# The end of a fused decoder layer: a new order of the last pair, the layer norms and the FFN passes

### Which function is being tuned?

```python
x = x + mamba(layernorm(x))        # 128 heads of 64, 8 groups; gated, group-normed, projected out to 512
x = x + xattn(layernorm(x), ctx)   # q1, q2 = fake_quant(...); q1 @ q2
x = x + ffn(layernorm(x))

def fake_quant(x, scale, zp):
    q = clip(round(x / scale + zp), 0, 255)
    return (q - zp) * scale

def ffn(x, W, b, A, Bmat, LiMEs):
    H = x @ W.T + b
    z = x @ A                                    # rank 32
    anchors = arange(1, T, 2)                    # every second token
    H_slice = H[:, anchors, :8]
    delta_slice = z[:, anchors] @ LiMEs.T        # 8 experts
    H_scale, d_scale = max(|H_slice|), max(|delta_slice|)      # over all anchors
    probs = softmax(0.5 * H_slice / H_scale + 0.5 * delta_slice / d_scale)
    mask = sigmoid((probs - second_largest(probs)) / 0.5)
    w = probs * mask;  w = w / (sum(w) + 1e-9)
    p_mix = repeat(w, 2) @ LiMEs                 # one weight row for two tokens
    return H + (z * p_mix) @ Bmat * 0.5
```

### Which lines change?

- The column products of both context halves run ahead of the last scan, the second half of the projection of the last two pairs is issued tile by tile, and the sums of squares come before the last pair's passes. The last pair's high and low halves get memory of their own.
- The context row is built as one matmul with two rows (a low part and a rest, times a vector of -1) in place of two matmuls with one row each.
- GpSimd normalises tiles 0 to 2 as x * r + (-mean * r), VectorE tile 3; before it was (x - mean) * r, GpSimd tiles 0 and 1.
- The gate matmul is done for the anchors (odd tokens) first, for the even tokens later. The maxima are spread by two matmuls with a broadcast column and the identity.
- FFN passes stand in other places of TensorE's stream, 25 of the 50 filling matmuls are gone, and ScalarE takes the two exponentials ahead of the copies of the even half.

```diff
@@ GpSimd
             def norm(t):
-                eng.wait_ge(ln_root, TT + t + 1)
-                eng.tensor_scalar(normed[:, t, :], acc[:, t, :], mv[:, t, 0:1], lnr[:, 1, t:t + 1],
-                                  ALU.subtract, ALU.mult).then_inc(ln_out, 1)
+                eng.wait_ge(ln_shift, t + 1)
+                eng.tensor_scalar(normed[:, t, :], acc[:, t, :], lnr[:, 1, t:t + 1], shiftn[:, t:t + 1],
+                                  ALU.mult, ALU.add).then_inc(ln_out, 1)
...
-            root(0, 0)
-            root(0, 1)
-            eng.wait_ge(c_hi, 2)
-            eng.tensor_tensor(row_lo[:, 1, :], ctxsum[0:1, 1, :], row_hi[:, 1, :].bitcast(f32),
-                              ALU.subtract).then_inc(c_lo_pool, 1)
-            root(0, 2)
-            root(0, 3)
-            for t in range(2):
+            two_rows(0)
+            root(0, 0)
+            two_rows(1)
+            for t in range(1, TT):
+                root(0, t)
+            for t in range(TT - 1):
                 root(1, t)
                 norm(t)
-            root(1, 2)
-            root(1, 3)
+            root(1, TT - 1)
@@ ScalarE
-            def gate_copy(t):
+            def anchor_copy(t):
                 eng.wait_ge(g_mm, t + 1)
-                eng.activation(zh[:, t * P:(t + 1) * P], ps_out[0:GATE, t, 0:P], ACT.Copy).then_inc(g_copy, 1)
+                eng.activation(halves[:, t, :, 1], ps_out[0:GATE, t, 0:P // 2], ACT.Copy).then_inc(g_copy, 1)
+            def other_copy(t):
+                eng.wait_ge(g_other, t + 1)
+                eng.activation(halves[0:RANK, t, :, 0], ps_out[0:RANK, t, P // 2:P], ACT.Copy).then_inc(z_copy, 1)
...
             eng.activation(ffn_small[:, 6], ffn_small[:, 5], ACT.Exp, scale=-2.0).then_inc(mix_act, 1)
+            for t in range(TT):
+                other_copy(t)
@@ VectorE
+            def norm_offset(t):
+                eng.wait_ge(ln_root, TT + t + 1)
+                eng.scalar_tensor_tensor(out=shiftn[:, t:t + 1], in0=mv[:, t, 0:1], scalar=-1.0,
+                                         in1=lnr[:, 1, t:t + 1], op0=ALU.mult, op1=ALU.mult).then_inc(ln_shift, 1)
...
+            whole(0)
             moments(0, 2)
             offset(1)
             spread(0, 2)
-            whole(0)
             last_group(3)
+            whole(1)
             moments(0, 3)
             offset(2)
             spread(0, 3)
-            whole(1)
+            cross(0)
             whole(2)
             offset(3)
-            cross(0)
+            second(0)
+            cross(1)
             whole(3)
-            cross(1)
+            norm_offset(0)
+            second(1)
             cross(2)
+            norm_offset(1)
+            second(2)
             cross(3)
-            norm(2)
+            norm_offset(2)
+            second(3)
             norm(3)
@@ TensorE
             column_products(0)
+            eng.wait_ge(dve_hiddt, PAIRS)
+            column_products(1)
+            scan_heads(PAIRS, 0)
...
             column_of_squares(0, sqacc)
-            scan_heads(PAIRS, 0)
-            project_out(PAIRS, GROUPS, 0, (1, 2, 3))
+            project_out(PAIRS, GROUPS, 0, (1,))
...
             last_two(1)
-            eng.wait_ge(dve_hiddt, PAIRS)
-            column_products(1)
-            project_out(PAIRS + 1, GROUPS, 1, (2,))
-            last_two(2)
-            project_out(PAIRS + 1, GROUPS, 1, (3,))
-            last_two(3)
+            for t in (2, 3):
+                project_out(PAIRS, GROUPS, 0, (t,))
+                project_out(PAIRS + 1, GROUPS, 1, (t,))
+                last_two(t)
...
-                mm(work[t][:], onesr[:], row_hi[:, b, :], start=True, stop=False)
-                mm(work[t][:], onesr[:], row_lo[:, b, :], start=False, stop=False)
+                mm(work[t][:], minus[:], row_two[:, b, :], start=True, stop=False)
...
-            keep_up(work[3], 2 * FILL)
-            context_row(0)
             keep_up(work[3], FILL)
             turn_rounded(0)
+            context_row(0)
             context_row(1)
             keep_up(work[3], FILL)
             cross(0)
             turn_rounded(1)
             context_row(2)
+            keep_up(work[3], FILL // 2)
+            cross(1)
             turn_rounded(2)
-            keep_up(work[3], FILL)
-            cross(1)
             context_row(3)
+            cross(2)
             turn_rounded(3)
-            cross(2)
+            turn_normed(0)
             cross(3)
-            turn_normed(0)
+            anchor_columns(0)
             turn_normed(1)
-            gate_columns(0)
             ffn(0, (0,))
+            anchor_columns(1)
             turn_normed(2)
-            gate_columns(1)
+            ffn(0, (1,))
             turn_normed(3)
-            gate_columns(2)
-            gate_columns(3)
+            anchor_columns(2)
+            anchor_columns(3)
+            ffn(1, (0,))
...
-            ffn(0, (1,))
+            ffn(0, (2,))
             eng.wait_ge(mix_dve, MIX_ABS)
-            tr(ps_out[0:2, 2, D // 2:D // 2 + P], ffn_one[:, 0, 0:2]).then_inc(mix_pe, 1)
-            ffn(0, (2,))
-            eng.wait_ge(mix_dve, MIX_SCALES)
-            mm(ps_out[:, 3, D // 2:D // 2 + 2], onesf[:], ffn_one[0:2, 4, 0:2], start=True, stop=True).then_inc(mix_pe, 1)
-            ffn(1)
-            ffn(2, (0, 1))
+            for n in range(2):
+                done = mm(ps_out[:, 3, (2 + n) * P:(3 + n) * P], ffn_one[:, 0, n:n + 1].broadcast_to([P, P]), ident[:],
+                          start=True, stop=True)
+            done.then_inc(mix_pe, 1)
+            ffn(1, (1, 2))
+            eng.wait_ge(mix_dve, MIX_LOGITS)
+            for t in range(TT):
+                other_columns(t)
+            ffn(2, (0,))
...
-            ffn(2, (2,))
+            ffn(2, (1, 2))
```

More of the change, by code:

```diff
@@ L108, in build @@
         bmat_sb = sb("bmat_sb", [RANK, D])
-        onesr = sb("onesr", [1, P], f32r)
+        minus = sb("minus", [2, P], f32r)
         ctx_first = sb("ctx_first", [P, D], bf16)
@@ L116, in build @@
         shiftq = sb("shiftq", [P, TT])
+        shiftn = sb("shiftn", [P, TT])
         biasb = sb("biasb", [P, D])
@@ L135, in build @@
         zh = v[0:GATE, :]
+        halves = zh.rearrange("r (t a two) -> r t a two", t=TT, two=2)
         zp = conv[0:RANK, :]
@@ L138, in build @@
         bmat = bmat_sb[:]
-        row_hi = win_hi[0:1, 0, :].rearrange("p (b d) -> p b d", b=B)
-        row_lo = win_hi[0:1, 1, :].rearrange("p (b d) -> p b d", b=B)
+        row_low = win_hi[0:2, 0, :].rearrange("p (b d) -> p b d", b=B)
+        row_two = win_hi[0:2, 1, :].rearrange("p (b d) -> p b d", b=B)
+        y_last_hi, y_last_lo = win_lo[:, 1, 0:T], win_lo[:, 1, T:2 * T]
         zst = y_hi[0:3 * RANK + 2, 0, :]
@@ L196, in build @@
         q_shift, q_scaled, q_whole = sem("q_shift"), sem("q_scaled"), sem("q_whole")
-        c_hi, c_lo, c_lo_pool = sem("c_hi"), sem("c_lo"), sem("c_lo_pool")
+        c_low, c_two, c_minus = sem("c_low"), sem("c_two"), sem("c_minus")
         dve_sq, ln_last, n_full, n_lo_pool = sem("dve_sq"), sem("ln_last"), sem("n_full"), sem("n_lo_pool")
+        ln_shift = sem("ln_shift")
         q_tr, q_copy = sem("q_tr"), sem("q_copy")
         x_mm, x_add, n_tr, n_hi, n_lo = sem("x_mm"), sem("x_add"), sem("n_tr"), sem("n_hi"), sem("n_lo")
+        g_other, z_copy = sem("g_other"), sem("z_copy")
         g_mm, g_copy, bias_row = sem("g_mm"), sem("g_copy"), sem("bias_row")
@@ L464, in n_lower, with two_rows @@
                                   ALU.subtract).then_inc(n_lo_pool, 1)
-            root(0, 0)
-            root(0, 1)
-            eng.wait_ge(c_hi, 2)
-            eng.tensor_tensor(row_lo[:, 1, :], ctxsum[0:1, 1, :], row_hi[:, 1, :].bitcast(f32),
-                              ALU.subtract).then_inc(c_lo_pool, 1)
-            root(0, 2)
-            root(0, 3)
-            for t in range(2):
+            def two_rows(b):
+                eng.wait_ge(c_low, b + 1)
+                eng.tensor_tensor(row_two[:, b, :], row_low[:, b, :].bitcast(f32), ctxsum[0:2, b, :],
+                                  ALU.subtract).then_inc(c_two, 1)
+            two_rows(0)
+            root(0, 0)
+            two_rows(1)
+            for t in range(1, TT):
+                root(0, t)
+            for t in range(TT - 1):
                 root(1, t)
                 norm(t)
-            root(1, 2)
-            root(1, 3)
+            root(1, TT - 1)
             n_lower(2)
@@ L657, in column_sums, with low_row @@
                 eng.wait_ge(act_exp, PAIRS)
-                eng.activation(ctxsum[0:1, b, :], work[1 + 2 * b][0:1, :], ACT.Identity, bias=qcon[0:1, 3:4],
-                               scale=qcon[0:1, 0:1]).then_inc(c_sum, 1)
+                eng.activation(ctxsum[0:2, b, :], work[1 + 2 * b][0:2, :], ACT.Identity, bias=qcon[0:2, 3:4],
+                               scale=qcon[0:2, 0:1]).then_inc(c_sum, 1)
+            def low_row(b):
                 eng.wait_ge(c_sum, b + 1)
```

(109 more changed lines are left out.)

3 lines of the change are left out of this document (1 added, 2 removed).

### What did one profiled run look like?

How to read it: one execution, slowest core, us unless ns; L and a number is a source line. 1 busy time by engine, 2 the same in 40 slices (tenths; PEclk the granted TensorE clock), 3 DMA queues, 4 the chain that set the end, 5 groups by cost and what they waited for, 6 DMA issues and landing times.

```text
span 789.7 us, 13488 instructions
## 1 busy us (share of the span) xinstructions
PE 774.6 (98%) x4275; PEld 611.2 (77%) x4275; DVE 636.4 (81%) x753; ACT 596.5 (76%) x1055; POOL 696.3 (88%) x553
## 2 busy tenths in 40 slices
PE   8989899999999999999999999999999999999997
PEld 7767677877887777877787777877787778877765
DVE  6888787888879886889779886888778778798875
ACT  5799677788778877788678877787687877788552
POOL 6689999899889998899889998999899998899551
PEclk9999999999999999999999999999999999999999
DMA  8356243344254433444243324434343333431001
GB/s 327 119 159 209 91 135 101 128 135 133 67 160 133 133 111 115 133 131 127 74 160 127 116 99 131 135 113 129 109 133 116 122 123 100 136 114 66 1 2 54
DMA packets 58028, 94.94 MB, mean 120 GB/s; under 512 B 13168, under 2 KB 46064, under 8 KB 58000
## 3 DMA queue, kind: packets, MB, share of 16 engines
q1 hardware_dynamic: 57712, 94.06, 37.6%
q10 hardware_dynamic: 288, 0.52, 0.2%
HBM read 93.26 MB, written 1.31 MB: 120 GB/s over the span
## 4 chain that ended last, share of the span: by engine, by line
PE 90%; POOL 4%; DVE 3%; ACT 2%; issue 1%; DMA 0%; DVEq 0%; POOLq 0%; ACTq 0%
PE ps_z L1222 25%; PE ps_out L1357 21%; PE ps_h L1222 21%; PE ps_y L1344 11%; PE ps_t L1195 4%; POOL win_lo L305 1%; PE ps_out L1195 1%; PE ps_t L1367 1%; DVE conv L814 1%; DMA acc<-in_x 0%; POOL csx L343 0%; POOL wout_lo L310 0%; POOL win_hi L296 0%; PE ps_h L1330 0%; PE ps_t L1330 0%
## 5 line engine op out<-in xcount | busy, mean ns | idle before, releaser
L305 POOL TENSOR_TENSOR win_lo<-w_raw,win_hi 128x1024 fp32r<-128x1024 f32 x64 | 182.0, 2843 | 9.7 <-DMA csx<-cs_rows 4.7
L604 ACT ACTIVATE decay<-csx,cs_own 128x256 f32<-128x256 f32 (+1 forms) x512 | 184.4, 443 | 0.8
L814 DVE SCALAR_TENSOR_TENSOR conv<-ps_h,par,conv 128x510 f32<-128x510 f32 (+2 forms) x192 | 142.9, 744 | 20.0 <-ACT conv L533 15.4
L604 ACT ACT_TABLE_LOAD x63 | 80.8, 1283 | 90.0 <-PE ps_y L1344 82.0
L899 DVE TENSOR_TENSOR decay<-decay,cbm 128x1536 f32<-128x1536 f32 x64 | 145.5, 2273 | 0.3 <-ACT decay L604 0.3
L343 POOL TENSOR_SCALAR_AFFINE_SELECT csx<-csx 128x512 f32<-128x512 f32 x128 | 109.3, 877 | 2.5 <-DMA csx<-cs_rows 2.5
L958 DVE SCALAR_TENSOR_TENSOR v<-hidT,par,ps_y 128x512 f32<-128x512 f32 x64 | 47.8, 747 | 78.3 <-PE ps_y L1344 78.2
L1357 PE MATMUL ps_out<-wout_hi,y_hi 128*128 128x512 f32 x252 | 100.3, 398 | 0.0
L1344 PE MATMUL ps_y<-decay,hid_dt 128*64 128x256 f32 (+1 forms) x1024 | 97.3, 332 | 2.4 <-DVE decay L899 1.3
L1357 PE MATMUL ps_out<-wout_lo,y_hi 128*128 128x512 f32 x252 | 99.6, 395 | 0.0
L1357 PE MATMUL ps_out<-wout_hi,y_lo 128*128 128x512 f32 x252 | 99.3, 394 | 0.0
(11 more groups left out here) (323 smaller groups left out, 1509.6 us busy)
## 6 DMA issues: line engine op xcount, KB each, us to landing
w_raw<-in_wmain SPq DMA_DIRECT2D x64, 768.0 KB, 5.9
csx<-cs_rows SPq DMA_DIRECT2D x128, 256.0 KB, 3.5
bc_raw<-in_wbc SPq DMA_DIRECT2D x8, 517.0 KB, 5.3
ctx_raw<-in_ctx SPq DMA_DIRECT2D x1, 2048.0 KB, 14.5
par<-in_wpar SPq DMA_DIRECT2D x64, 4.0 KB, 3.6
bc_raw<-in_wffn SPq DMA_DIRECT2D x2, 512.0 KB, 4.9
out_x<-acc SPq DMA_DIRECT2D x4, 256.0 KB, 2.6
acc<-in_x ACTq DMA_DIRECT2D x2, 256.0 KB, 3.9
```

Of the source, the lines that this page charges most:

```text
L305: eng.tensor_tensor(win_lo[:, r2, :], w_raw[:, r4, 0:W_IN], win_hi[:, r2, :].bitcast(f32), ALU.subtract).then_inc(low_win, 1)
L604: done = eng.activation(decay[:, r2, b, h, lo:lo + n], csx[:, r2, b, h, lo:lo + n], ACT.Exp, bias=cs_own[:, r2, t, h:h + 1])
L814: eng.scalar_tensor_tensor(out=out_b[:, :, back:], in0=src_b[:, :, 0:S - back], scalar=w[:, TAPS - 1 - back:TAPS - back], in1=out_b[:, :, ...
```

### What were the times without the change?

| | before |
|---|---|
| time, median of 3 runs | 791.51 us |
| the profiled execution, time | 791.84 us |
| the profiled execution, span | 789.7 us |
| mean granted TensorE clock | 0.995 |
| TensorE busy | 774.6 us, 98% |
| TensorE weight load busy | 611.2 us, 77% |
| GpSimd busy | 696.3 us, 88% |
| VectorE busy | 636.4 us, 81% |
| ScalarE busy | 596.5 us, 76% |
| last TensorE work of the loop's last pair ends | 751 us |
| last adapt matmul ends | 785.3 us |

### What did the forecast say?

TensorE was taken to bound most of the last 50 us: -1.7 (fillers) - 0.9 (context rows) - 1.85 (gaps) + 0.4 (split gates, maxima) = -4.05 us, from 791.5 to about 787.5 us; range 785.3 to 790.0 us.

### Did it help?

Change in run time: -0.33%.

The changed kernel takes 788.31 us, the median of 20 runs (786.79 to 794.08), against 790.87 us for the kernel before, also 20 runs. The ratio is 0.9967, 95% interval 0.9953 to 0.9981: 2.6 us faster, between 1.5 and 3.7 us. The adapt matmuls in the table, one for each tile, add the experts' term to the FFN; the last of them is TensorE's last matmul.

A forecast was written before the change was run, and what follows sets the result against it.

The forecast's parts named there:

- the second: Whole kernel: time within 0.5% of the kernel before, chance 0.46; faster by more had 0.50, slower 0.04.
- Form of the norm: GpSimd's layer norm behind the loop: product and sum takes 770 ns against 2078 ns, freeing 1.3 us for each norm.
- TensorE's gaps: TensorE's waits for VectorE and GpSimd behind the loop, 1.85 us, should mostly be filled by FFN passes issued earlier.
- new gaps: Behind the loop, VectorE, close to full, may leave some 0.5 us of them on TensorE.
- Fillers: TensorE behind the loop: 25 of 50 filling matmuls go, at 0.67 us for ten, so 1.7 us less.
- Split gates and maxima: TensorE behind the loop: gate matmuls in two 64-column halves and broadcast of two maxima add 0.4 us together.
- strongest way to the other side: TensorE behind the loop: 2 us of new waits and split matmuls costing as much as whole ones (2 us) give 791.5 us.
- Context rows: TensorE behind the loop: four of eight context-row matmuls at 0.23 us go, 0.9 us less.
- VectorE starts 1.3 us sooner: Layer-norm chain: six of nine projection passes go behind tile 0 and squares are summed earlier, so VectorE starts about 1.3 us sooner.
- The clock: Behind the loop: a drop of the granted clock in a gap would carry the adverse 791.5 us to 793 us.

### Why was the prediction right in direction and too large in size?

The forecast was 787.5 us, 4.05 us less, with a range of 785.3 to 790.0 us; measured were 788.31 us and a ratio of 0.9967 (0.9953 to 0.9981), 2.6 us less. The interval of 1.5 to 3.7 us excludes 4.05 us. The gain is 0.33%, so of the forecast's cases the second came true, within 0.5% (chance 0.46), and not faster by more than that (0.50).

The main cause of the gain is GpSimd's norm as x * r + (-mean * r). One norm of 128x512 takes 768 ns in this form and 2078 ns as (x - mean) * r. With the old form put back alone in the changed kernel, the stretch from the last turning of hidT to the last adapt matmul takes 49.54 us in place of 47.42 us, 2.12 us more, which is more than the whole net gain of that stretch (49.08 to 47.42 us, 1.66 us). TensorE's idle time in the stretch is then 2.58 us in place of 0.81 us. Put alone into the kernel before, the new form gives 0.81 us. In the new order it is worth more because GpSimd takes three norms there, and with the long form all three stand in the chain of waits. Each figure is from one trace; the total times agree with the first (790.06 us with the old form back) but do not settle it, as the intervals overlap, and do not show the second (ratio to the kernel before 1.0002, 0.9977 to 1.0028). The second cause is the 25 filling matmuls left out, 1.12 to 1.57 us, which the lower clock took back for the most part.

- **Form of the norm, forecast at 1.3 us for each.** Right, in size as well: 1.31 us for each. The forecast drew it from a row of the kernel before, a product and sum of the same shape at 770 ns. It used it only as a condition, so that the norms keep up; the runs show that the gaps close by it. The Trainium skill, "GPSIMD Engine Reference", section 3.1, puts the best case of 512 elements at 768 ns, which the 768 ns measured here agree with.
- **TensorE's gaps, 1.85 us, to be filled by FFN passes issued earlier.** The mechanism was right: with two of the passes moved back the stretch took 0.88 us more. The size was too large: TensorE's idle time in the stretch fell from 2.15 to 0.81 us, 1.34 us. Of what is left, two waits for ScalarE's copy of the turned tile, ahead of the cross products of tiles 2 and 3, are new and come from the new order (0.77 us each in the chain, 0.35 us each as idle time); with the fillers put back they are there too. The forecast allowed 0.5 us for new gaps, but as a remark and not as a term of the sum.
- **Fillers, counted at their full 1.7 us.** Near or too large, by the comparison. With the 25 fillers put back the stretch took 47.58 us, and the clock held. Against the other changed kernel whose clock held (passes moved between the sums of squares, 46.46 us) that is 1.12 us; there a part of the filling would have been waiting anyway. Against the changed kernel it is 1.57 us from tile 3's last projection pass on (32.68 and 31.11 us).
- **Split gates and maxima, +0.4 us.** About right: the gate matmuls took some 3.9 us before (1.00, 1.00 and 1.89 us in the chain), and after it some 2.5 us for the anchors (0.58 and 0.58 us, and 1.34 us from the start of the last two to the next pass) and 1.96 us for the rest. The forecast's strongest way to the other side was split matmuls that cost as much as whole ones and 2 us of new waits behind ScalarE's copies. A split group cost 0.58 us against 1.00 us, and the new waits came, but at 0.70 us of idle time. **Context rows, -0.9 us:** not tested by itself.
- **VectorE starts 1.3 us sooner.** This failed. Its first sum of a tile started 10.34 us behind the start of the stretch, against 10.67 us before, 0.33 us sooner, and it waited 1.20 us for TensorE's passes, which ran at half clock. In the run with the fillers put back, whose clock held, it was 9.78 us, 0.89 us sooner: not 1.3 us either.
- **The clock.** The forecast took every projection pass at full clock and named a drop only for a gap. It fell in no gap: TensorE was busy 5.00 of 5.00 us, with 24 one-column matmuls of the sums of squares and three passes between them, and then ran at 1.2 GHz, a share of 0.50, from about 743.5 to 746.9 us. Passes took 0.43 us in place of 0.23 us, and tile 3's last pass started 1.7 us later than before. With three passes moved between the last two groups of squares the clock stayed at 1.00 and the stretch took 46.46 us, 0.96 us less. That move also lets VectorE start later (10.37 us against 9.78 us), so the fall itself may have cost more, up to the 1.41 us by which tile 3's last pass came later than in the run with the fillers, an estimate. With the squares gathered in the kernel before, the clock fell there as well. The total times do not show this gain: 790.81 us with the passes moved, against 788.31 us.

The Trainium skill, "TensorE: Matmul & The Clock Gate", section "Part 1: The HAM clock gate", ties the clock to how busy the engine has been, with 1.2 and 2.4 GHz as the two levels. The two levels agree with the 0.50 and 1.00 here. By the busy share of the trace, 1.00, no fall would have been expected. The page also says that the transition point varies from run to run, and that agrees: in four traces the fall began from about 1.6 to 2.3 us behind the start of the group of 16.

The step that failed, then, is the sum of TensorE's work. The forecast had 2.2 us less work (fillers and context rows out, 0.4 us back) and 1.85 us less of gaps. In the profiled execution the busy time in the stretch fell by 0.32 us (46.93 to 46.61 us) and the gaps by 1.34 us, together the 1.66 us. Most of the missing work is the clock, which was no term: the stretch with the fillers put back and the clock at 1.00 took 47.58 us, 0.16 us more than with the fillers out and the clock fallen, where the forecast had 1.7 us. Of these 1.54 us the fall took 0.96 to 1.4 us and the fillers, worth less than counted, the rest. The last 0.3 us of missing work stays open.

How many of the 20 timed runs had the fall cannot be read from their times. Their mean granted clocks hint that most had it. Such a fall takes 0.002 off the mean of a run (an estimate: 3.4 us at half the clock in 786 us). None of the 20 runs of the changed kernel shows more than 0.998, while 9 of 50 runs of the kernel before, timed beside the experiments, show 0.999 or 1.000. A fall elsewhere counts the same, so this is a hint only, and what makes the median's 2.6 us more than the stretch's 1.66 us stays open.

### What carries over to other kernels?

Gathering tiny matmuls moves more than their own time: when one-column matmuls are put next to each other, look at the granted clock of the stretch behind them, and try keeping wide matmuls between the groups. Before a form of an elementwise operation on GpSimd is accepted, look in the trace for another pair of operations on the same shape; here product and sum was 2.7 times as fast as difference and product. When fillers or gaps are counted as a gain, ask what TensorE would wait for next in their place; and where runs differ at the start, measure a late change from a fixed point shortly before it.

### What did the runs show of the hardware?

- The granted clock fell to 0.50 (from about 743.5 to 746.9 us in the changed kernel) although TensorE was busy all the time, in four of five traces with 24 one-column matmuls close together and in none of three with them apart; the start of the fall differed, from about 1.6 to 2.3 us behind the start of the group of 16.
- GpSimd's tensor_scalar on 128x512 f32 takes 768 ns with product and sum and 2078 ns with difference and product, both with two scalars per partition, in each of the four traces that were read for it (767, 768, 2078 and 2078 ns).
- Eight traces with the same loop code start its last turning from 734.02 to 738.77 us, a spread that arises in the first 100 us. There the clock falls at other places from trace to trace: the stretches of 10 us with 0.83 begin at 10 and 80 us in the kernel before, at 80 us in the changed one, at 40 us in the kernel with the squares apart, and there is none in the first 110 us in the one with the old norm form. Which of this sets the start was not tested.
